# The last attention layer of a graph network: turns of eight tiles, the divisor put into the variance, shift and residual summed in PSUM

### What is the reference?

```python
def _gat_conv(x, src, dst, W, a_src, a_dst, b, concat):
    h = (x @ W).reshape(N, H, C)
    ...
    p = jnp.exp(e - m[dst])
    z = jax.ops.segment_sum(p, dst, num_segments=N)
    alpha = p / (z[dst] + 1e-16)
    msg = h[src] * alpha[:, :, None]
    out = jax.ops.segment_sum(msg, dst, num_segments=N)
    ...
    return out + b
...
h = _gat_conv(h, src, dst, W2, a_src2, a_dst2, b2, concat=False)
mu = h.mean(axis=-1, keepdims=True)
var = jnp.mean((h - mu) ** 2, axis=-1, keepdims=True)
return (h - mu) * jax.lax.rsqrt(var + LN_EPS) * gamma + beta
...
x = _layernorm(x + _L3_gnn_ref(x, ...))    # (x - mean) / sqrt(var + 1e-05)
```

### What does the change do?

It gives the last attention layer's rows a stage of their own, with 25 turns of eight tiles. The edges are weighed by ACT, one activation for each tile, and no longer by POOL. The own row, its weight and the sum are joined in one SCALAR_TENSOR_TENSOR for each tile. The average is not divided: the row before the division is normalized, and the variance gets the divisor squared times 1e-05 added in place of 1e-05. After the first norm and the multiplication by gamma, beta (a matmul of one row of ones with a row of beta), the residual rows (a matmul with the identity) and the scaled rows (another) are accumulated in PSUM; DVE takes the second moments from PSUM and ACT normalizes out of PSUM. Scatters past the side row's tile are left away.

```diff
@@ -150,7 +150,8 @@
-        biases = {k: sb("bias_" + k, [1, TS, D]) for k in ("L0_gnn_b_self", "L1_gnn_b_l0", "L1_gnn_b_l1")}
+        biases = {k: sb("bias_" + k, [1, TS, D]) for k in ("L0_gnn_b_self", "L1_gnn_b_l0", "L1_gnn_b_l1", "L3_gnn_beta")}
+        lastbeta = biases["L3_gnn_beta"]
...
+            if k_ == 2:
...
+                    TL = 2 * TS
+                    TURNS = TP // TL
+                    acc = sb(cpre + "acc", [P, 2 * TL, W], fp32, c)
+                    own = [sb(cpre + f"own{i}", [P, TL, TW], fp32, c) for i in range(2)]
+                    x3in = [sb(cpre + f"x3_{i}", [P, TL, D], fp32, c) for i in range(2)]
+                    z = [sb(cpre + f"z{i}", [P, TL, D], fp32, c) for i in range(2)]
+                    res = [sb(cpre + f"res{i}", [P, TL, D], fp32, c) for i in range(2)]
+                    psU = [[pb(cpre + f"psU{i}_{q}", [P, TS, D], c) for q in range(2)] for i in range(2)]
+                    psC = pb(cpre + "psC", [P, W], c)
...
+                    def tiles_put(n):
+                        return min(TL, SIDE + 1 - n * TL)
+
+                    def ends_here(s):
+                        return isinstance(s.n, int) and s.n == TURNS - 1
...
+                            def load(s):
+                                wait(sp, s_with, free(s, TL))
+                                sp.dma_start(own[s.par][:, :, :], turn_rows(table, s.n)).then_inc(loaded[s.par], 16)
+
+                            def load_x3(s):
+                                wait(sp, s_x3, free(s, 1))
+                                sp.dma_start(x3in[s.par][:, :, :], turn_rows(X3, s.n)).then_inc(x3_loaded[s.par], 16)
+
+                            def keep(s):
+                                if ends_here(s):
+                                    sp.wait_ge(s_sum, EPP)
+                                    sp.dma_start(turn_rows(GS, s.n)[:, 0:TS, :], acc[:, s.par * TL:s.par * TL + TS, :]).then_inc(kept[s.par], 16)
+                                    return
+                                sp.wait_ge(s_sum, s.n * TL + TL)
+                                sp.dma_start(turn_rows(GS, s.n), acc[:, s.par * TL:(s.par + 1) * TL, :]).then_inc(kept[s.par], 16)
+
+                            pipelined(sp, [(load, 2), (load_x3, 1), (keep, 1)], TURNS)
...
+                            def lead_sums(s):
+                                if ends_here(s):
+                                    for i in range(2):
+                                        pool.wait_ge(kept[i], 16 * len(range(i, TURNS, 2)))
+                                    gather(pool, cap[:, :], GS, leadslot[:, 0:1], s_lead, last_slot)
+
+                            def scatter(s):
+                                pool.wait_ge(s_res, s.n + 1)
+                                for k in range(tiles_put(s.n)):
+                                    scatter_rows(pool, out, res[s.par][:, k, :], outidx[:, s.n * TL + k:s.n * TL + k + 1], put[s.par], last_node)
+
+                            unrolled(pool, [(scatter, -3), (lead_sums, 1)], TURNS, ends=3)
+                            for i in range(2):
+                                pool.wait_ge(put[i], 16 * sum(tiles_put(n) for n in range(i, TURNS, 2)))
+
+                            def carry(s):
+                                if ends_here(s):
+                                    pe.wait_ge(s_sum, EPP)
+                                    t.matmul(psC[:, :], mleft[:, :], acc[:, (SIDE - 1) % (2 * TL), :], start=True, stop=True).then_inc(s_carry, 1)
+
+                            def place_residual(s):
+
+                                wait(pe, s_res, s.n - 1)
+                                for q in range(2):
+                                    t.matmul(psU[s.par][q][:, :, :], ones[0:1, :], lastbeta[0:1, :, :], start=True, stop=False)
+                                pe.wait_ge(x3_loaded[s.par], arrived(s))
+                                for q in range(2):
+                                    m = t.matmul(psU[s.par][q][:, :, :], ident[:, :], x3in[s.par][:, q * TS:(q + 1) * TS, :], start=False, stop=False)
+                                m.then_inc(s_x3, 1)
+
+                            def add_scaled(s):
+                                pe.wait_ge(s_scaled, s.n + 1)
+                                for q in range(2):
+                                    m = t.matmul(psU[s.par][q][:, :, :], ident[:, :], z[s.par][:, q * TS:(q + 1) * TS, :], start=False, stop=True)
+                                m.then_inc(s_added, 1)
+
+                            pipelined(pe, [(carry, 1), (add_scaled, -1), (place_residual, 0)], TURNS)
...
+                            sc = nc.scalar
+
+                            def weigh(s):
+                                for k in range(TS if ends_here(s) else TL):
+                                    x = xrow[:, bass.ds(s.n * TL + k, 1), 0:D].rearrange("p a f -> p (a f)")
+                                    w = xrow[:, bass.ds(s.n * TL + k, 1), D:W].rearrange("p a f -> p (a f)")
+                                    sc.activation(x, x, ACT.Copy, scale=w).then_inc(s_wtd, 1)
+
+                            def first_std(s):
+                                act.wait_ge(s_var1, s.n + 1)
+                                sc.activation(sd[:, 0, 0:TL], var[:, 0, 0:TL], ACT.Sqrt).then_inc(s_std1, 1)
+
+                            def first_norm(s):
+                                normalize(act, s, 0, z[s.par], z[s.par], 0, s_norm1, s_app1, TL)
+
+                            def second_std(s):
+                                deviate(act, s, 1, 0, s_var2, s_std2, TL)
+
+                            def second_norm(s):
+                                act.wait_ge(s_norm2, s.n + 1)
+                                wait(act, put[s.par], (s.n - s.par) * (TL * 8))
+                                for j in range(TL):
+                                    m = sc.activation(res[s.par][:, j, :], psU[s.par][j // TS][:, j % TS, :], ACT.Identity, bias=nmr[:, 1, j:j + 1], scale=rstd[:, 1, j:j + 1])
+                                m.then_inc(s_res, 1)
+
+                            pipelined(act, [(weigh, 3), (first_std, -1), (second_std, -2), (first_norm, -1), (second_norm, -2)], TURNS, ends=3)
...
+                            ch1, ch1b, ch2, ch2b = Chain(dve, s_ch1, TL + 5), Chain(dve, s_ch1b, 1), Chain(dve, s_ch2, TL + 4), Chain(dve, s_ch2b, 1)
+
+                            def scan(k):
+                                def part(s):
+                                    if k == 0:
+                                        wait(dve, kept[s.par], (s.n - s.par) * 8)
+                                        wait(dve, s_with, (s.n - 1) * TL)
+                                        wait(dve, s_den, s.n * 2 - 2)
+                                    n, slot = s.n * TL + k, s.par * TL + k
+                                    if ends_here(s) and k >= TS:
+                                        if k == TS:
+                                            dve.wait_ge(s_carry, 1)
+                                            dve.wait_ge(s_lead, leads[0])
+                                            v.tensor_tensor(acc[:, slot, :], psC[:, :], cap[:, :], ALU.add).then_inc(s_sum, 1)
+                                            v.memset(acc[:, slot + 1:slot + TS, :], 0.0).then_inc(s_sum, TS - 1)
+                                        return
+                                    dve.wait_ge(s_wtd, n + 1)
+                                    wait(dve, s_sum, n)
+                                    v.scalar_tensor_tensor(acc[:, slot, :], acc[:, (slot - 1) % (2 * TL), :], same[:, bass.ds(n, 1)],
+                                                           xrow[:, bass.ds(n, 1), 0:W].rearrange("p a w -> p (a w)"), ALU.mult, ALU.add).then_inc(s_sum, 1)
+                                return part
+
+                            def with_own(k):
+                                def part(s):
+                                    if k == 0:
+                                        dve.wait_ge(loaded[s.par], arrived(s))
+                                        wait(dve, s_added, s.n - 1)
+                                    dve.wait_ge(s_sum, s.n * TL + k + 1)
+                                    v.scalar_tensor_tensor(z[s.par][:, k, :], own[s.par][:, k, 0:D], pself[:, bass.ds(s.n * TL + k, 1), 0],
+                                                           acc[:, s.par * TL + k, 0:D], ALU.mult, ALU.add).then_inc(s_with, 1)
+                                return part
+
+                            def divisor(s):
+                                dve.wait_ge(s_sum, s.n * TL + TL)
+                                wait(dve, s_var1, s.n)
+                                v.scalar_tensor_tensor(den[:, :], acc[:, s.par * TL:(s.par + 1) * TL, D], 1e-16, pself[:, bass.ds(s.n * TL, TL), 0], ALU.add, ALU.add).then_inc(s_den, 1)
+                                dve.wait_ge(s_den, s.n * 2 + 1)
```

(140 more changed lines are left out.)

18 lines of the change are left out of this document (3 added, 15 removed).

### What did one profiled run look like?

One profiled execution on the slowest core, in us unless ns is written; L12 is line 12 of the kernel. 1 busy time (PEld: TensorE's weight loads), 2 busy tenths in 40 slices (PEclk: granted clock), 3 DMA queues, 4 the chain that ended last, 5 costly groups with the idle time before them and its releaser, 6 DMA issues. The chain is left out here.

```text
span 7177.0 us, 92771 instructions
## 1 busy us (share of the span) xinstructions
PE 3964.5 (55%) x19082; PEld 2849.3 (40%) x19082; DVE 4821.9 (67%) x15331; ACT 3396.4 (47%) x8205; POOL 4062.3 (57%) x3636
## 2 busy tenths in 40 slices
PE   4877898898867776665535344266894502410000
PEld 1344566666644554444323232156793401410000
DVE  5788566656655665665656566488548687876997
ACT  0022366666666775554555444377441363245333
POOL 3773455655646776776777777300463174466454
PEclk8999999999978888666555555588995555555555
DMA  4200122222224444443557666599893563454332
GB/s 169 75 0 0 48 74 81 80 74 81 75 74 143 164 164 136 122 123 104 166 143 164 151 183 186 197 336 334 302 328 111 175 212 112 142 179 145 100 97 75
DMA packets 445416, 1008.66 MB, mean 141 GB/s; under 512 B 108780, under 2 KB 113775, under 8 KB 445228
## 3 DMA queue, kind: packets, MB, share of 16 engines
q1 hardware_dynamic: 337420, 854.84, 34.1%
q0 software_dynamic: 107808, 151.92, 10.3%
HBM read 519.90 MB, written 493.63 MB: 141 GB/s over the span
## 5 line engine op out<-in xcount | busy, mean ns | idle before, releaser
L525 POOL DMA_INDIRECT xrow<-T,gidx x588 | 618.3, 1052 | 711.9 <-POOLq L548 508.2
L525 POOL DMA_INDIRECT r_X<-E,gidxb x392 | 431.0, 1100 | 152.0 <-issue 111.3
L985 PE MATMUL psX<-mask,X 128*128 128x512 f32 x784 | 418.0, 660 | 131.9 <-ACT eT L1055 118.4
L1414 PE MATMUL r_psO<-bias_L_gnn_b_l,ones 1*128 1x512 f32 x400 | 275.6, 774 | 328.4 <-ACT r_xT L1443 328.4
L488 ACT ACTIVATE sd<-var,epsc 128x4 f32<-128x4 f32 (+2 forms) x500 | 150.1, 300 | 629.2 <-DVE var L506 447.7
L1673 PE MATMUL r_psO<-bias_L_gnn_b_l,ones 1*128 1x512 f32 x200 | 205.5, 1128 | 436.6 <-ACT r_z L1711 436.6
L998 PEld LDWEIGHTS psM<-wrel,eT 128*128 128x128 f32 x3136 | 405.2, 203 | 89.2 <-issue 89.2
L525 POOL DMA_INDIRECT X<-in_x_dram,srcidx x196 | 217.0, 1107 | 369.8 <-PE psX L985 304.5
L1140 DVE SCALAR_TENSOR_TENSOR acc<-acc,same,psM 128x128 f32<-128x128 f32 x196 | 68.0, 347 | 521.7 <-PE psM L998 517.9
L998 PE MATMUL psM<-wrel,eT 128*128 128x128 f32 x3136 | 404.3, 285 | 0.0
L2345 POOL DMA_INDIRECT out_dram<-r_s_res,outidx x200 | 209.1, 1046 | 267.5 <-ACT r_s_res L493 221.1
(11 more groups left out here) (415 smaller groups left out, 14772.4 us busy)
## 6 DMA issues: line engine op xcount, KB each, us to landing
T<-r_lin_out SPq DMA_DIRECT2D x100, 544.0 KB, 7.0
r_s_own<-T SPq DMA_DIRECT2D x150, 272.0 KB, 2.9
AS<-r_acc SPq DMA_DIRECT2D x147, 256.0 KB, 4.3
T<-n_tout SPq DMA_DIRECT2D x50, 544.0 KB
r_lin_nodes<-T SPq DMA_DIRECT2D x50, 544.0 KB, 6.1
T<-r_s_tout SPq DMA_DIRECT2D x100, 272.0 KB, 2.1
r_fin_nodes<-T SPq DMA_DIRECT2D x50, 544.0 KB, 3.8
GS<-r_s_acc SPq DMA_DIRECT2D x98, 264.0 KB, 2.1
```

The source lines that it names most:

```text
L525: pool.indirect_dma_start(out=dst, out_offset=None, in_=table, in_offset=bass.IndirectOffsetOnAxis(ap=index, axis=0), bounds_check=last, o ...
L985: m = t.matmul(psX[:, half * 512:(half + 1) * 512], X[:, s.par * TS + k, :], mask[:, k % 2, half * 512:(half + 1) * 512], start=True, stop ...
L1414: t.matmul(ps[:, :, :], ones[0:1, :], biases[f"L1_gnn_b_l{k_}"][0:1, :, :], start=True, stop=False)
```

### How fast was the old version?

| | |
|---|---|
| time, median of 3 runs (7181.29 to 7187.56) | 7181.43 us |
| profiled execution, its time / its span | 7178.77 us / 7177.0 us |
| busy share of the span: PE, DVE, ACT, POOL | 55%, 67%, 47%, 57% |
| DVE busy tenths, last 4 of 40 slices | 6, 9, 9, 7 |
| PE busy tenths, last 4 of 40 slices | 0, 0, 0, 0 |
| granted TensorE clock, last 4 slices | 0.5 in each |
| first scan work of the last stage on DVE (the clearing of `acc`) | 6634.48 us |
| last scatter of the stage | 7164.1 us |

### Faster or slower?

The kernel now needs 2.5% less time.

| | before | changed |
|---|---|---|
| time, median of 4 runs | 7184.24 us (7181.29 to 7187.56) | 7005.59 us (6997.69 to 7012.93) |
| ratio | | 0.9748, interval 0.9734 to 0.9763 |
| profiled execution, span | 7177.0 us | 7004.4 us |
| clearing of `acc`, the first DVE work of the last stage | 6634.48 us | 6648.38 us |
| last stage, from there to the end | 542.5 us | 356.0 us |

The change took 178.7 us from the median. In the profiled pair the last stage itself became 186.5 us shorter, and it began 13.9 us later, behind code that is the same in both.

A forecast was written before the change was run, and what follows sets the result against it. DVE was taken to bound the last stage: 25 turns of 13.0 us make 325 us, plus about 45 us, 370 in place of 543; 173 us go, 8 us kept back, giving 7016 us, range 6990 to 7060.

The forecast's parts named there:

- What DVE loses and gains: Last stage, DVE work for eight tiles: from 20.4 us to about 13.0 us.
- wide passes: Last stage on DVE: own share, sum, average, beta and residual passes go, 7.8 us less for eight tiles.
- small operations: Last stage on DVE: moments and factors once for eight tiles, 14 of about 0.15 us less, 2.1 us.
- joined operations: Last stage on DVE: eight added per turn at 0.27 to 0.35 us, together 2.2 to 2.8 us.
- The residual pass that waited behind POOL: Last stage on DVE: the residual pass, often waiting behind POOL, goes, priced at 1.15 us.
- That the other engines fit under DVE: Last stage, per turn: ACT 10.5 us, PE 10.3 us, POOL 10.4 us, all under DVE's 13.0 us.
- The chain first moments, root, factors, norm, gamma: Last stage, loop through DVE and ACT: closes within a turn with little slack, about 12.6 us.
- The feared case: Last stage: PE's streams and norms don't overlap the next turn, 21.5 us a turn, kernel near 7221 us; slower given 0.02.
- The ends, the mis-sized term: Last stage: filling, the last turn's second norm and scatters, and closing, about 45 us beside 25 turns of 325 us.
- the 8 us kept back for handoffs: Last stage: 8 us held back from the 173 us gain for handoffs between the engines.

### Why was the prediction right?

**The main cause.** The last stage was bound by DVE before and after (busy 181 and then 179 of 200 us in the middle of it), and what the change cut is above all DVE's work for a tile: eight tiles took 20.4 us before and 12.85 us after (24 turns in 308.4 us, from the first gamma pass to the last). The stage went from 542.5 to 356.0 us. Single parts put back on the changed kernel give their prices there: turns of four in place of eight cost 76.6 us, beta and residual on DVE 55.6 us, dividing the average 23.0 us, own row and sum apart 3.6 us. The weighing, moved to ACT alone on the kernel before, brought 26.2 us. Together they are 185.0 of 186.5 us, a sum that closes in part by chance: DVE's waits for ACT's roots fell from 20.6 to 0.4 us, which is in none of the parts, and 19.5 of the 76.6 us are issue gaps that the kernel before did not have.

**What DVE loses and gains.** The prediction took 7.8 us of wide passes and 2.1 us of small operations from the 20.4 us of eight tiles, added 2.2 to 2.8 us of joined operations (own row times weight plus sum, one operation for each tile) and came to 13.0 us; measured were 12.85 us with the one wait of 10.0 us for the side row's gather among them, 12.4 without it. The weights within the sum were partly off, and that they cancel is luck. The small operations were put at 14 of 0.15 us, 2.1 us a turn; going back to turns of four cost 76.6 us, 3.1 us for eight tiles, 0.8 us of it issue gaps that come twice too. Put at nothing were DVE's waits for ACT's roots, 0.8 us for eight tiles before and near nothing after, and, the other way, issue gaps on DVE, none before and 0.5 us a turn after. The joined operations for own row and sum were worth nothing by themselves: eight of them at 0.27 us from start to start are 2.1 us, two wide passes of 1.14 us are 2.3, and with the two passes the kernel took 7004.38 us.

**The residual pass that waited behind POOL.** It was priced by its mean of 1149 ns in the middle of the stage against 683 of its like; over all 50 passes the mean is 1094. With ACT weighing on the kernel before, every pass took 692 ns, which is 20.1 us of the 26.2 by which the stage fell. Before, 19 of the 50 passes had taken 1.75 us, longer by the length of one POOL pass (1.07). On the changed kernel the same work on POOL costs about double: with it put back there, in passes of 1.93 us for eight tiles, each of 18 passes in a row met a DVE operation with two inputs from SBUF, which took 2.5 to 2.8 us in place of 0.35 or 0.17, and the stage grew by 49.6 us. The Trainium skill's page "SBUF — State Buffer", in the section "SBUF: two separate sides", says that VectorE with two SBUF inputs and GpSimd take turns at a shared port pair by an exclusive lock held for the whole instruction. The trace agrees in size: the DVE operation grew by 2.2 us beside a POOL pass of 1.93. Which of the two held the pair first its records don't show; DVE's begins 0.5 us ahead of POOL's and ends behind it. In a turn of the changed kernel DVE's longest stretch without a two-input operation is eight moments in a row, 1.7 us and shorter than POOL's pass, so that a pass can hardly miss; before, 25 of POOL's 49 shorter passes met no DVE operation that grew.

**That the other engines fit under DVE.** ACT was put at 10.5 us a turn, PE at 10.3, POOL at 10.4. PE's matmuls (beta, the residual rows, the scaled rows) took 9.2 us a turn. At the lower clock, 1.2 GHz, two streams of 512 columns took 3.8 us, over the 1.7 us each that was estimated, and six 11.3 us; at the higher one, 2.4 GHz, two took 1.98 us. The granted clock was 0.50 throughout this stage in the kernel before, where PE was idle, and 0.70 on average in the middle of it with PE at work. It didn't matter for the time: a turn with all of PE's work at the lower clock took 12.6 us, the next one, with all of it at the higher, 13.15. Of the other two, ACT's operations fill 9.0 us in a turn from the middle of the stage, and POOL's scatters start 1.28 us apart, 10.2 us for eight. DVE waited for PE's sums once at the second moments, 3.8 us, and for ACT's first norm 6.4 us in 25 turns. The chain first moments, root, factors, norm, gamma, which the prediction put at about 12.6 us with little slack, has little: ACT's norm ends 0.3 us before gamma in that turn, and in the first and last turns, written out and not looped and 11.7 us long, gamma waits 0.2 to 0.3 us for it. The feared case, with PE's streams and the norms laid end to end and 21.5 us a turn, did not come: putting the sums back on DVE made the stage longer by 55.6 us, not shorter.

**The ends, the mis-sized term.** The prediction counted 25 turns and 45 us for filling, the end and the closing, 370 us. From the first gamma pass to the last are 24 turns, and the stage outside of them took 47.6 us, so about one turn of 13.0 us was counted too many, and the 8 us kept back for handoffs were not needed: 356.0 us and not 378. Against that, the stage began 13.9 us later in the profiled pair, which the prediction did not have. These partly cancel, which is luck, and the forecast of 7016 us stands 10 us above the measured 7005.59.

**What stays open** is the later begin. The kernels before and after and the six of the experiments have the same instructions ahead of the stage, apart from the load of one small row of beta, and it began anywhere from 6634.5 to 6650.0 us; with own row and sum apart, a kernel that has that row too, it began at 6640.9, and in the kernel before with ACT weighing, which has not, at 6641.3. The lag of the changed kernel grows over the stages ahead (3.5 us at the first edge matmul, 769.2 against 772.7 us; about 6 at 2000 us and 14 to 17 from 3000 us on). One trace of each can't tell a cost of the change from the spread of the stages ahead of it.

### What carries over to other kernels?

Where one engine is at 90% in a stage, price a change as that engine's work for a unit of output, by times from start to start and not by record lengths, and then check only that each other engine's sum stays under it. Small fixed-cost operations are the first thing to halve by larger turns (76.6 us on the changed kernel, more than any pass that was removed). Elementwise work moved from POOL to ACT gives DVE back about the length of each POOL pass that meets an operation with two SBUF inputs: 1.06 us in 19 of 50 steps before, 2.3 us in nearly every turn of the changed kernel. Joining two wide passes into many narrow ones brings next to nothing (3.6 us). Parts put back one by one give prices on the changed kernel; that they add up to the whole does not show that nothing else changed.

### What was not expected of the hardware?

A turn in the hardware loop is slower than the same turn written out. In the changed kernel the turns whose gamma starts at 6895.05, 6906.91 and 6918.61 us (written out) are 11.9 and 11.7 us apart, those at 6766.17, 6779.33, 6791.94, 6805.09 (looped) 13.2, 12.6 and 13.2. Before scans and joined operations of the loop, and in no written-out turn, DVE's sequencer has register operations (for the slices whose place depends on the turn's number, as far as the program shows):

```profile
L2417 DVEq FUSED_REGOPS  x128: 86/86/93, 6694.6 to 6896.6; - x128
L2427 DVEq FUSED_REGOPS  x128: 46/52/71, 6695.1 to 6896.8; - x128
```

These are duration in ns (least, median, most) and the first and last start. With 128 of each there are 8 in each of 16 looped turns. DVE has gaps beside them in the looped turns alone, marked "issue" after the moments and smaller ones between pairs:

```profile
6785.09 0.35 DVE L2417 SCALAR_TENSOR_TENSOR r_t_acc<-r_t_acc,same,xrow 128x129 f32<-128x129 f32 x1 [0.52 <-issue]
...
6788.55 0.35 DVE L2417 SCALAR_TENSOR_TENSOR r_t_acc<-r_t_acc,same,xrow 128x129 f32<-128x129 f32 x1 [0.15 <-issue]
6788.82 0.34 DVE L2427 SCALAR_TENSOR_TENSOR r_t_z<-r_t_own,pself,r_t_acc 128x128 f32<-128x128 f32 x1
6789.14 0.35 DVE L2417 SCALAR_TENSOR_TENSOR r_t_acc<-r_t_acc,same,xrow 128x129 f32<-128x129 f32 x1
```

The next scan starts 0.32 us after the joined operation, where in the written-out turns it is 0.26. A loop turn costs some 1.2 us more, about 19 us for the 16 of them (an estimate from these distances; that the register operations are the cause is an inference, and a stage without the loop was not tried). The kernel before has the same: its four-tile turns are 9.3 to 9.5 us apart at the head (6655.71, 6665.04, 6674.48, 6683.93 us) and by turns 9.9 and 10.8 us in the loop (6891.27, 6901.21, 6911.98 us). With ACT weighing there, which takes the waits behind POOL away, they are 9.3 at the head and 9.7 to 9.8 in the loop; the changed kernel in turns of four has 7.4 and then 7.9 and 8.6.

A scan that directly follows a scan starts 0.46 us after it (nine of them in 4.02 us at the head of the changed stage), against 0.26 us for an operation that does not need the last one's result; another kind of operation between two scans hides that.
